# Sorted experts in a written-out program with the down products one block later, and a pair stage in runs of three, three and two

**Profile.** How to read it: one execution, slowest core, us unless ns; L and a number is a source line. 1 busy time by engine, 2 the same in 40 slices (tenths; PEclk the granted TensorE clock), 3 DMA queues, 4 the chain that set the end, 5 groups by cost and what they waited for, 6 DMA issues and landing times. The chain is left out here.

```text
span 3997.4 us, 58289 instructions
## 1 busy us (share of the span) xinstructions
PE 3569.0 (89%) x20077; PEld 2097.5 (52%) x20078; DVE 1404.4 (35%) x3265; ACT 1753.2 (44%) x2520; POOL 254.5 (6%) x316
## 2 busy tenths in 40 slices
PE   4999999999999999999999976666667999998997
PEld 3555555555555555555555544444454555556886
DVE  4121212212122121221212134322226777777556
ACT  4444444444444444444444442322222655555433
POOL 0000000000000000000000003300001111113111
PEclk9999999999999999999999987777776999999998
DMA  6100001000001000001000015711114433334122
GB/s 249 46 12 12 22 12 43 11 22 12 12 22 33 22 11 12 22 12 43 12 14 20 12 59 197 265 45 45 45 41 77 79 65 63 60 61 134 48 68 73
DMA packets 133628, 210.77 MB, mean 53 GB/s; under 512 B 12144, under 2 KB 102160, under 8 KB 128016
## 3 DMA queue, kind: packets, MB, share of 16 engines
q1 hardware_dynamic: 125072, 182.12, 16.4%
q0 software_dynamic: 8320, 25.17, 1.9%
HBM read 129.38 MB, written 77.59 MB: 52 GB/s over the span
## 5 line engine op out<-in xcount | busy, mean ns | idle before, releaser
L458 ACT ACTIVATE probs<-f_ps 128x1024 f32<-128x1024 f32 x1026 | 994.4, 1021 | 1192.6 <-PE f_ps L351 1192.6
L362 PE MATMUL acc<-probs,nat 128*64 128x512 f32 x4096 | 992.6, 606 | 0.0
L362 PEld LDWEIGHTS acc<-probs,nat 128*64 128x64 f32 x4096 | 248.9, 136 | 476.0 <-issue 328.2
L351 PE MATMUL f_ps<-uv_high 64*128 64x512 f32 x2052 | 460.4, 445 | 5.6 <-issue 3.2
L902 ACT ACTIVATE att_probs<-att_st 128x1024 f32<-128x1024 f32 (+3 forms) x388 | 297.4, 812 | 269.4 <-PE att_st L831 269.1
L351 PE MATMUL f_ps<-uv_low,uv_high 64*128 64x512 f32 x2052 | 406.5, 393 | 0.0
L351 PE MATMUL f_ps<-uv_high,uv_low 64*128 64x512 f32 x2052 | 402.0, 388 | 0.0
L814 PE MATMUL att_s<-att_k_stack,att_q_stack 96*128 96x512 f32 x836 | 301.2, 410 | 42.0 <-DMA att_q_stack<-qk_low 22.3
L491 DVE TENSOR_SCALAR proj<-misc 128x512 f32<-128x512 f32 x132 | 91.2, 692 | 675.5 <-PE misc L391 675.5
L351 PEld LDWEIGHTS f_ps<-uv_high 64*128 64x128 f32 x2052 | 192.3, 184 | 219.2 <-ACT probs L458 106.3
L937 DVE CUSTOM_DVE_ANT_0 att_unused<-att_s,att_mask 128x128 bf16<-128x128 f32 (+3 forms) x554 | 254.8, 484 | 94.1 <-PE att_s L814 90.2
(11 more groups left out here) (223 smaller groups left out, 4477.4 us busy)
## 6 DMA issues: line engine op xcount, KB each, us to landing
w<-packed_factors SPq DMA_DIRECT2D x34, 1024.0 KB, 4.8
sorted_rows<-zeros SPq DMA_DIRECT2D x72, 128.0 KB, 2.1
moe_rows<-sorted_rows SPq DMA_DIRECT2D x72, 128.0 KB, 2.0
sorted_out<-moe_res SPq DMA_DIRECT2D x72, 128.0 KB, 1.7
att_k_stack<-qk_high SPq DMA_DIRECT2D x36, 256.0 KB, 7.1
att_q_stack<-qk_high SPq DMA_DIRECT2D x72, 128.0 KB, 5.8
att_v_win<-v_aug SPq DMA_DIRECT2D x18, 512.0 KB, 9.7
packed_factors<-factor_records SPq DMA_DIRECT2D x8, 1024.0 KB, 9.5
```

The lines of the kernel that those rows point to most:

```text
L351: last = nc.tensor.matmul(f_ps[:, s % 2, h, :], mine[part, kind, rows], other[part, 1 - kind, cols], start=(n == 0), stop=(n == 2))
L362: last = nc.tensor.matmul(acc[h * R:(h + 1) * R, chunk, :], nat[par][:, kind, blk, h * R:(h + 1) * R], probs[:, s % 4, h, :], start=(blk = ...
L458: nc.scalar.activation(probs[:, s % 4, :, :], f_ps[:, s % 2, :, :], ACT.Sigmoid).then_inc(probs_ready, 1)
```

**Starting point.**

| what | value |
|---|---|
| time, median of 3 runs | 4000.16 us (3999.72 to 4000.28) |
| the profiled execution | 3998.86 us, span 3997.4 us |
| busy over the span | PE 89%, ACT 44%, DVE 35% |
| pair stage, 110 to 2390 us | PE busy 2253.49 of 2280.00 us, granted clock 1.00 |
| expert stage, 2590 to 3010 us | PE busy 260.39 of 420.00 us, granted clock 0.80 |

**Reference program.**

```
z = layernorm(x)                                  # x: 4 x 1024 x 256
qz_u, qz_v = z @ U.T * SCALE, z @ V.T * SCALE     # 16 channels of rank 64
F  = einsum('bcsr,bctr->bcst', qz_u, qz_v)
qh = sigmoid(F)
m1 = einsum('bcst,bctr->bcsr', qh, qz_v)
m2 = einsum('bcst,bcsr->bctr', qh, qz_u)
x  = x + (m1 @ U + m2 @ V) * SCALE
y  = layernorm(x)
...                                               # attention and a dense feed-forward
topw, topi = top_k(softmax(y @ router_w), 2)      # 8 experts
g  = silu(y @ ew1[e]) * (y @ ew3[e])
eo = g @ ew2[e]
moe = sum(topw * eo[topi])
x  = x + dense_out + rmsnorm(moe)
```

**Modification.** In the pair stage the 32 steps of a turn are grouped in runs of 3, 3 and 2 in place of 16 twos, all eight row blocks of one column chunk come before the next chunk, f_ps has three slots in place of two, and acc and misc have one bank each in place of two. The factors are loaded in two halves. Each of the 12 runs of a turn carries one job. In the expert stage TensorE's program is written out for all 72 blocks, each block loads one register, and the down products come one block later; ScalarE's order follows.

```diff
+    GROUPS = STEPS // BLK
+    RUNS = [[g * BLK + i for i in run] for g in range(GROUPS) for run in ((0, 1, 2), (3, 4, 5), (6, 7))]
...
-        f_ps = ctx.enter_context(nc.psum_tensor("f_ps", [P, 2, 2, CHUNK], F32))
-        acc = ctx.enter_context(nc.psum_tensor("acc", [P, 2, CHUNK], F32))
-        misc = ctx.enter_context(nc.psum_tensor("misc", [P, 2, CHUNK], F32))
+        f_ps = ctx.enter_context(nc.psum_tensor("f_ps", [P, 3, 2, CHUNK], F32))
+        acc = ctx.enter_context(nc.psum_tensor("acc", [P, CHUNK], F32))
+        misc = ctx.enter_context(nc.psum_tensor("misc", [P, CHUNK], F32))
...
-        P_AT = {5: 0, 6: 1, 8: 2, 9: 3}
-        N_AT = {10: 0, 11: 1, 12: 2, 13: 3}
+        P_AT = {4: 0, 5: 1, 6: 2, 7: 3}
+        N_AT = {8: 0, 9: 1, 10: 2, 11: 3}
+        def place(s):
+            return s // 16, s % 8, s % 16 // 8
...
                 if blk == 0:
-                    pe.wait_ge(msg_low_ready, 2 + turn * 4 + (chunk - 1 if kind == 0 else chunk + 1))
+                    pe.wait_ge(msg_low_ready, 2 + turn * GROUPS + s // BLK)
...
             def g_job(slot, g, count):
-                pe.wait_ge(misc_read, count - 1)
+                pe.wait_ge(misc_read, count)
...
+                    for n, run in enumerate(RUNS):
+                        ahead = n + 1 < len(RUNS)
+                        if not ahead:
                             pe.wait_ge(split_done, turn * 2 + 4)
+                        for s in RUNS[n + 1] if ahead else RUNS[0]:
+                            pe.wait_ge(probs_ready, (turn if ahead else turn + 1) * STEPS + sigmoid_of(s) + 1)
+                            f_step(par if ahead else 1 - par, s)
...
+                        for s in run:
+                            msg_step(par, s, turn)
...
             turn_rows(0, 0)
             turn_rows(1, 1)
+            owner = [expert_of(b) for b in range(2)]
             pe.wait_ge(w_ready, E)
-            up_rows(0, 0, expert_of(0))
-            with pe.Fori(0, B // LAP - 1, 1) as lap:
-                owner = [expert_of(lap * LAP + i) for i in range(LAP + 1)]
-                for i in range(LAP):
-                    b = lap * LAP + i
-                    turn_rows(i + 2, b + 2)
-                    up_rows(i + 1, b + 1, owner[i + 1])
-                    turn_gate(i, b)
-                    down_rows(i, b, owner[i])
...
+            up_rows(0, 0, owner[0])
+            for b in range(B + 1):
                 if b + 2 < B:
+                    turn_rows(b + 2, b + 2)
                 if b + 1 < B:
+                    up_rows(b + 1, b + 1, owner[b + 1])
+                if b + 2 < B:
+                    owner.append(expert_of(b + 2))
+                if b < B:
+                    turn_gate(b, b)
+                if b >= 1:
+                    down_rows(b - 1, b - 1, owner[b - 1])
...
                     silu_part(i + 2, b + 2)
+                    g_part(i + 1, b + 1)
                     res_part(i, b)
-                    g_part(i + 1, b + 1)
```

More of the change, by code:

```diff
@@ L260, in stage_pairs @@
     NEW = 8
+    GROUPS = STEPS // BLK
+    RUNS = [[g * BLK + i for i in run] for g in range(GROUPS) for run in ((0, 1, 2), (3, 4, 5), (6, 7))]
+    RUN_OF = {s: (n, i) for n, run in enumerate(RUNS) for i, s in enumerate(run)}
     with ExitStack() as ctx:
@@ L272, in stage_pairs @@
         nat = [sb(f"nat{i}", [P, 2, BLK, P], F32) for i in range(2)]
-        probs = sb("probs", [P, 4, 2, CHUNK], F32)
+        probs = sb("probs", [P, 2, 3, 2, CHUNK], F32)
         msg_high = sb("msg_high", [P, 2, seq], F32R)
@@ L277, in stage_pairs @@
         zeros = sb("zeros", [P, D], F32)
-        f_ps = ctx.enter_context(nc.psum_tensor("f_ps", [P, 2, 2, CHUNK], F32))
-        acc = ctx.enter_context(nc.psum_tensor("acc", [P, 2, CHUNK], F32))
-        misc = ctx.enter_context(nc.psum_tensor("misc", [P, 2, CHUNK], F32))
-        w_in = sem("w_in")
+        f_ps = ctx.enter_context(nc.psum_tensor("f_ps", [P, 3, 2, CHUNK], F32))
+        acc = ctx.enter_context(nc.psum_tensor("acc", [P, CHUNK], F32))
+        misc = ctx.enter_context(nc.psum_tensor("misc", [P, CHUNK], F32))
+        turned_in, natural_in = sem("turned_in"), sem("natural_in")
         zeros_set = sem("zeros_set")
@@ L302, in stage_pairs, with sigmoid_of, load @@
         G_AT = {0: 0, 1: 1, 2: 2, 3: 3}
-        P_AT = {5: 0, 6: 1, 8: 2, 9: 3}
-        N_AT = {10: 0, 11: 1, 12: 2, 13: 3}
+        P_AT = {4: 0, 5: 1, 6: 2, 7: 3}
+        N_AT = {8: 0, 9: 1, 10: 2, 11: 3}
+        def place(s):
+            return s // 16, s % 8, s % 16 // 8
+        def sigmoid_of(s):
+            n, i = RUN_OF[s]
+            if i < len(RUNS[n - 1]):
+                return RUNS[n - 1][i] - (STEPS if n == 0 else 0)
+            return RUNS[n - 2][i] - (STEPS if n < 2 else 0)
         @block.sync
         def _(sp):
[L308 to L314, removed]
+            def load(slot, turn, part, done):
+                rows = slice(4 * part, 4 * part + 4)
+                src = packed[turn % pairs] if isinstance(turn, int) else \
+                    packed[bass.ds(turn % pairs, 1)].rearrange("o p n -> (o p) n")
+                sp.dma_start(w[slot][:, rows, :].rearrange("p r d -> p (r d)").bitcast(F32),
+                             src[:, 4 * part * D:4 * (part + 1) * D]).then_inc(done, 16)
+            for slot in range(2):
+                load(slot, slot, 0, turned_in)
+                load(slot, slot, 1, natural_in)
             sp.wait_ge(zeros_set, 1)
@@ L322, in _ @@
                     sp.wait_ge(misc_read, turn * JOBS + NEW + 4)
-                    load_w(1 - par, turn + 1)
+                    load(1 - par, turn + 1, 1, natural_in)
+                    sp.wait_ge(misc_read, turn * JOBS + NEW + 8)
+                    load(par, turn + 2, 0, turned_in)
         @block.gpsimd
@@ L343, in f_step @@
             def f_step(par, s):
-                kind, blk, chunk = s // 16, s % 16 // 2, s % 2
+                kind, blk, chunk = place(s)
                 rows = slice(blk * P, (blk + 1) * P)
@@ L350, in f_step @@
                         part = slice(h * R, (h + 1) * R)
-                        last = nc.tensor.matmul(f_ps[:, s % 2, h, :], mine[part, kind, rows],
+                        last = nc.tensor.matmul(f_ps[:, RUN_OF[s][1], h, :], mine[part, kind, rows],
                                                 other[part, 1 - kind, cols], start=(n == 0), stop=(n == 2))
@@ L355, in msg_step @@
             def msg_step(par, s, turn):
-                kind, blk, chunk = s // 16, s % 16 // 2, s % 2
+                kind, blk, chunk = place(s)
+                n, i = RUN_OF[s]
                 pe.wait_ge(probs_ready, turn * STEPS + s + 1)
                 if blk == 0:
-                    pe.wait_ge(msg_low_ready, 2 + turn * 4 + (chunk - 1 if kind == 0 else chunk + 1))
+                    pe.wait_ge(msg_low_ready, 2 + turn * GROUPS + s // BLK)
                 for h in range(2):
-                    last = nc.tensor.matmul(acc[h * R:(h + 1) * R, chunk, :], nat[par][:, kind, blk, h * R:(h + 1) * R],
-                                            probs[:, s % 4, h, :], start=(blk == 0), stop=(blk == BLK - 1))
+                    last = nc.tensor.matmul(acc[h * R:(h + 1) * R, :], nat[par][:, kind, blk, h * R:(h + 1) * R],
+                                            probs[:, n % 2, i, h, :], start=(blk == 0), stop=(blk == BLK - 1))
                 if blk == BLK - 1:
@@ L373, in g_job @@
                         for lhs, rhs in ((msg_high, f), (msg_high, f + 1), (msg_low, f)):
-                            last = nc.tensor.matmul(misc[:, g % 2, j * D:(j + 1) * D], lhs[:, kind, tok],
+                            last = nc.tensor.matmul(misc[:, j * D:(j + 1) * D], lhs[:, kind, tok],
                                                     w[slot][:, rhs, :], start=(n == 0), stop=(n == 5))
@@ L390, in p_job @@
                             rhs = z[:, k, bass.ds((turn // pairs) % batches * seq + chunk * CHUNK, CHUNK)]
-                        last = nc.tensor.matmul(misc[:, p % 2, :], lhs, rhs, start=(n == 0), stop=(n == 5))
+                        last = nc.tensor.matmul(misc[:, :], lhs, rhs, start=(n == 0), stop=(n == 5))
                         n += 1
@@ L396, in n_job @@
                 which, half = q // 2, q % 2
-                pe.wait_ge(misc_read, count - 1)
+                pe.wait_ge(misc_read, count)
                 for j in range(4):
                     blk = 4 * half + j
-                    last = nc.tensor.transpose(misc[:, q % 2, j * P:(j + 1) * P],
+                    last = nc.tensor.transpose(misc[:, j * P:(j + 1) * P],
                                                proj[:, which, blk * P:(blk + 1) * P], ident[:, :])
                 last.then_inc(misc_ready, 1)
-            pe.wait_ge(w_in, 32)
+            pe.wait_ge(turned_in, 32)
             for p in range(4):
-                p_job(0, p, 0, p if p >= 2 else None)
-            pe.wait_ge(misc_read, 4)
+                p_job(0, p, 0, p if p >= 1 else None)
```

(91 more changed lines are left out.)

**Forecast.** TensorE was taken to set the pace in both stages: 4000 us less 35 in the pair stage and 175 in the expert stage (418 to about 243) gives 3790 us, with a range of 3745 to 3835.

**After the run.** Change in run time: -6.8%.

The kernel takes 3727.05 us (median of 4 runs, 3724.62 to 3729.89) where the kernel before, run beside it, took 3999.94 us: a ratio of 0.9319 with a 95% interval of 0.9303 to 0.9335, 273 us less.

The account below looks back on a forecast made before the run.

Parts of the forecast that it names:

- the register load: Expert stage: one load per block, behind the up products, is partly hidden and costs 0.5 us, 36 us in all.
- the wait for the low half: Expert stage: down products one block behind remove TensorE's 1.35 us wait per block, leaving 2.81 us, 202 us for 72 blocks.
- the pair stage: Runs of three, three and two save 0.2 to 0.3 us per eight steps, 26 to 40 us, taken as 35.
- every load hidden: Expert stage: if all register loads are hidden, the kernel takes some 3755 us; with all exposed, some 3812.
- The long gap and the granted clock: Expert stage: without the 3.86 us gap at a lap's head, the granted clock should stay at full speed.
- The way to the other side: Expert stage: any one load or code fetching costs 3.86 us per block; kernel near 4030 us; slower by over 0.2%: 0.04.
- The single banks: Pair stage: one bank each for acc and misc costs nothing, as over 2.27 us of work covers clearing the bank.
- a like saving: Pair stage: message products save about as much as score products, which go from 6.32 to 6.12 us per eight steps.
- the 418 of the sum: Expert stage: the time before the change used in the forecast, falling to about 243 us, 175 us less.
- filling the pipeline: Expert stage: 5 us to fill the pipeline, included in the forecast stage time of about 243 us.

**Why the time fell by more than forecast.**

The forecast was 3790 us, 210 us less than before; the kernel took 3727 us, 273 us less. The main cause of the measured 273 us is the expert stage, which went from 423 to 185 us. Put into the kernel before by itself, its change made the kernel 222 us faster. Two causes share the stage's 238 us. With the new order alone, down products a block later but still in laps of four, the stage took 276 us; written out with a load per block alone, in the old order, it took 301 us. They overlap by 31 us (147 + 122 against 238).

The forecast had the direction and the two mechanisms in the expert stage right. What failed were sizes of its sum: the register load, charged at 36 us where it cost nothing, the wait for the low half, 20 us too small, and the pair stage, 11 us too small. The load alone does not explain the miss: the prediction's own sum with every load hidden was some 3755 us, still 28 us too long.

**The wait for the low half of the gate.** The prediction said that down products a block later would remove this wait. The mechanism was right: a block went from 4.16 to 2.53 us. The term was sized by the matmul row's idle time, 1.35 us, which left 2.81 us a block. But between the starts of the gate's transposes and of the down products 1.73 us shrank to 0.14 us, which is 1.59 us. The row counts from a modelled end of the transposes, 0.38 us after their start, though the next matmul can start 0.14 us after that start. This makes 0.24 of the 0.28 us by which a block was taken too long; the 0.28 us over 72 blocks were 20 us of the miss. The Trainium skill, page "Perfetto Trace Analysis", section "Per-instruction lifecycle: what the profiler-reported window actually captures", says that a matmul's end in a profile is an estimate from its size. That fits the trace, where this end lies 0.38 us after the start of the transposes and the next matmul starts at 0.14 us; when they really ended no run here shows.

**The register load.** The prediction divided a lap's gap of 3.86 us by its five loads, about 0.8 us each, and charged 0.5 us a block, 36 us in all. This step failed most: one load a block cost nothing. A block with one load took 2.53 us, and so did blocks without any, inside the laps of four with the new order (2.53 us). With three, five and seven loads a block took 3.53, 4.76 and 6.05 us, 0.63 us per further load. This fits a sequencer (the part of TensorE that works through its program) that runs ahead of the matmuls: a load then costs nothing while the issue of the block's instructions and the load together need less than the matmuls' 2.53 us; by the slope they need 2.27 us, an estimate. The right question was whether a block's issue with the load is longer than its matmuls, not which part of a load can be hidden. Five loads at 0.63 us are also only 3.15 us of the lap's 3.86 us. With the new order, five in a row without a loop gave a gap of 1.90 us, six at the head of a lap 3.49 us. The sixth load accounts for 0.63 us of the difference; the other 1.0 us goes with the loop (an estimate), and what in the loop costs it no run isolated.

**The long gap and the granted clock.** The prediction said that without the gap the clock stays at full speed. It did: 0.79 before and 0.99 after. In the old order without laps it was 0.99 too, although TensorE idled 1.35 us in every block; with loads in bursts, and gaps of 1.90 us at every fourth block, it was 0.89, and matmuls behind a gap took 0.63 instead of 0.39 us, the 1.2 GHz level. So the laps cost more than their gaps. Writing out alone took 122 us off the stage: 59 us of them are the busy time of the same 1148 matmuls, which fell from 263 to 204 us as the clock rose, and 63 us are idle time. The kernel before shows that idle time in the second of these lines, 64.4 us at 17 heads of laps:

```profile
PE moe_down L1288 <- DVE moe_g_low L1387: 87.4, 67, 1.4
PE moe_rows_t L1259 <- issue: 64.4, 17, 3.9
```

(waits of TensorE in the kernel before, 2600 to 3000 us: total, times, longest).

**The way to the other side.** It was that any one load, or the fetching of code, costs the whole 3.86 us, so that each block pays it and the kernel ends near 4030 us. It fell: 72 blocks written out run with TensorE busy in 184.86 of 186.00 us. The Trainium skill, page "Runtime: NRT & Kernel Launch", section "Instruction fetch mechanics", says that a long straight program is streamed in while it runs, and that a taken branch to code outside the part at hand forces a fetch. The straight program's lack of any gap agrees with the first; what part of the loop's 1.0 us is a fetch no run here shows.

**The pair stage.** The prediction gave runs of three, three and two 0.2 to 0.3 us per eight steps, 35 us, and nothing for the single banks. Eight steps fell from 13.80 to 13.45 us, and the stage by 55 us from its first to its last score product; with runs of two put back it took 2263 us again, against 2265 us before and 2210 us after, so the run length is the cause. The mechanism was right and its size too small: the score products saved 0.20 us per eight steps, as the prediction worked out, and the message products 0.15 us, so 0.35 us where the forecast took 0.27 (35 us over 128 chains), although its own words, 0.20 us and a like saving, add up to 0.4. The whole stage shows 0.43 us (55 us over 128 chains), and 0.41 of it was lost again with runs of two; where the 0.08 us beyond the products come from was not isolated. The single banks, which the forecast put at nothing, did cost something at the very start: the later projections of the first turn wait 0.78 us each for VectorE's copy, the transposes behind them wait too, and the score products begin 8.4 us later, though the projections themselves begin only 0.2 us later; that leaves 46 of the 55 us. In the steady state TensorE's waits show no cost of them.

**What the prediction did not have.** The unchanged part behind the experts took 988.3 us before and 997.6 us after; TensorE's waits at the score products of the attention, for nothing that the profile shows, grew from 18.6 to 31.6 us. With the loads in bursts these waits were 19.2 us and the part took 988.5 us. But with the expert stage changed alone they were 25.0 us and the part took 1001.0 us, so they are not all of it. Each of these is one execution; the cause was not tried and stays open.

In sum the forecast missed 63 us in the expert stage (36 for the loads, 20 for the wait, 5 because the stage before took 423 us and not the 418 of the sum, 2 for filling the pipeline) and 11 us in the pair stage; 9 us behind the experts and 2 us between the stages went the other way. That is the 63 us by which the kernel was faster than forecast.

**What to carry to other kernels.**

Size a wait on a stream of matmuls by the distance between starts, compared with that distance where nothing waits, and not by an idle time that begins at a modelled end. Price sequencer work, such as register loads, by comparing a block's whole issue time with its matmul time: in these runs one load below it was free, from three on each further load was paid in full at 0.63 us, and loads spread over the blocks cost far less than five in a row at every fourth block (a stage of 185 against 246 us). A gap on TensorE is paid twice where the granted clock falls behind it.

**What the runs showed of the hardware.**

Beyond what the matmuls cover, a register load on TensorE lengthened a block by 0.63 us (the rise from 3.53 to 6.05 us with four more loads a block). Idle times of 1.35 us in every block of 4.16 us left the granted clock at 0.99, and of about 0.75 us in every block of 3.53 us at 1.00, while gaps of 1.90 us at every fourth block, in a stream that otherwise ran without a break, brought it to 0.89. These programs differ in the gaps' length, in the work between them and in the order of the products, and which of these matters was not tried.
